# Four-layer conditional sequence model: the end of the last layer in two token halves, and the last layer's modulations in another block

**Profiler page.** The page is one execution under the profiler, slowest core; times in us unless marked ns, Lnnn a source line. Parts: engine busy times, 40 slices in busy tenths (PEclk is TensorE's granted clock), DMA queues, the critical chain, the costliest instruction groups (busy, mean ns, idle before and its releaser), DMA issues.

```text
span 4745.9 us, 83397 instructions
## 1 busy us (share of the span) xinstructions
PE 4452.3 (94%) x32864; PEld 3714.4 (78%) x32864; DVE 4158.2 (88%) x4039; ACT 4127.5 (87%) x6872; POOL 4005.6 (84%) x1078
## 2 busy tenths in 40 slices
PE   8989899899899998999999999999999999999997
PEld 5448788788778884458888888888888888888885
DVE  6658989989989986759999998999998999989995
ACT  3559899899899974569999999999999999999995
POOL 4439899889889984448999998999998999989995
PEclk8999999999999999999999999999999999999999
DMA  3001111111111121011121211211211212111110
GB/s 124 1 15 50 45 50 50 45 46 46 50 45 46 55 67 38 1 39 54 55 74 54 75 54 50 79 55 54 80 53 47 80 59 75 54 50 60 63 59 32
DMA packets 89812, 252.72 MB, mean 53 GB/s; under 512 B 12224, under 2 KB 25920, under 8 KB 89424
## 3 DMA queue, kind: packets, MB, share of 16 engines
q1 hardware_dynamic: 89424, 247.40, 15.2%
HBM read 243.70 MB, written 3.67 MB: 52 GB/s over the span
## 4 chain that ended last, share of the span: by engine, by line
PE 48%; ACT 20%; POOL 15%; DVE 9%; issue 7%; DVEq 0%; DMA 0%; POOLq 0%; SPq 0%; ACTq 0%
PE psum L944 12%; PE psum L728 10%; PE psum L930 9%; POOL work L2195 8%; PE psum L927 7%; ACT weights_c L1445 6%; PE psum L1040 5%; POOL weights_c L2195 5%; DVE work L1837 4%; ACT weights_c L1460 4%; ACT work L1445 3%; ACT work L1460 3%; DVE weights_c L1837 2%; PE psum L1116 1%; ACT L1239 1%
## 5 line engine op out<-in xcount | busy, mean ns | idle before, releaser
L2195 POOL TENSOR_TENSOR work<-work,weights_a 128x2048 f32<-128x2048 f32 x512 | 2332.3, 4577 | 239.4 <-DVE work L1837 237.3
L1837 DVE TENSOR_TENSOR_SCAN work<-weights_c,psum 128x512 f32<-128x512 f32 x1366 | 1571.9, 1201 | 112.0 <-PE psum L930 104.7
L944 PE MATMUL psum<-ident,work 128*128 128x128 f32 x8192 | 1240.9, 275 | 20.1 <-POOL work L2195 19.8
L2195 POOL TENSOR_TENSOR weights_c<-weights_c,weights_a 128x2048 f32<-128x2048 f32 x256 | 1167.7, 4578 | 70.3 <-DVE weights_c L1837 69.3
L1445 ACT ACTIVATE work<-work,decay 128x504 f32<-128x504 f32 x1366 | 963.8, 706 | 54.2 <-DVE weights_c L1837 26.4
L944 PEld LDWEIGHTS psum<-ident,work 128*128 128x128 f32 x8192 | 967.6, 142 | 32.6 <-POOL work L2195 31.7
L930 PE MATMUL psum<-ident,work 128*128 128x128 f32 x5464 | 937.9, 274 | 0.0
L1837 DVE TENSOR_TENSOR_SCAN work<-work,psum 128x512 f32<-128x512 f32 x682 | 791.0, 1201 | 45.1 <-PE psum L930 35.7
L1837 DVE TENSOR_TENSOR_SCAN weights_c<-work,psum 128x512 f32<-128x512 f32 x684 | 792.3, 1201 | 38.9 <-PE psum L930 33.2
L930 PE MATMUL psum<-ident,weights_c 128*128 128x128 f32 x3752 | 696.6, 275 | 0.0
L930 PEld LDWEIGHTS psum<-ident,work 128*128 128x128 f32 x5464 | 672.2, 143 | 0.0
(11 more groups left out here) (175 smaller groups left out, 6500.8 us busy)
## 6 DMA issues: line engine op xcount, KB each, us to landing
weights_a<-c_rows SPq DMA_DIRECT2D x384, 512.0 KB, 3.6
weights_c<-in_L_cond_fwd_in_w SPq DMA_DIRECT2D x8, 512.0 KB, 6.4
weights_c<-in_L_cond_fwd_xproj_w SPq DMA_DIRECT2D x4, 1024.0 KB, 7.8
weights_c<-in_L_cond_bwd_in_w SPq DMA_DIRECT2D x8, 512.0 KB, 5.9
weights_c<-in_L_cond_bwd_xproj_w SPq DMA_DIRECT2D x4, 1024.0 KB, 7.8
x_stream<-in_x_t SPq DMA_DIRECT2D x4, 512.0 KB, 8.5
weights_a<-in_L_cond_w SPq DMA_DIRECT2D x2, 1024.0 KB, 15.4
weights_a<-in_L_cond_W SPq DMA_DIRECT2D x2, 1024.0 KB, 8.4
```

The source lines that it names most:

```text
L944: last = nc.tensor.matmul(PS[:, t, j * P:(j + 1) * P], buf["ring"][s % RING][:, j, t * P:(t + 1) * P], IDENT[:, :], start=begins, stop=((s ...
L1837: v.tensor_tensor_scan(buf["ring"][s % RING][:, j, along], buf["decay"][q % DECAYS][:, along], PS[:, 4 + q % LOOKAHEAD, along], 0.0, ALU.mult,
L2195: g.tensor_tensor(state, state, buf["c"][:, s // 2 % 2, s % 2, :].unsqueeze(1).broadcast_to([P, DC, T]), ALU.mult).then_inc(ss["prod_ready ...
```

**Timings so far.**

| what | value |
|---|---|
| median of 3 runs | 4747.78 us (4743.54 to 4748.67) |
| profiled execution, its own time | 4748.14 us |
| its span in the profile | 4745.9 us |
| mean granted TensorE clock | 0.979 |
| busy: PE, DVE, ACT, POOL | 94%, 88%, 87%, 84% |
| HBM traffic | 52 GB/s over the span |

**Computes.**

```python
def _adaln(x, c, w, b):
    mod = (c @ w + b)[:, None, :]
    shift, scale, gate = jnp.split(mod, 3, axis=-1)
    mu = jnp.mean(x, axis=-1, keepdims=True)
    var = jnp.var(x, axis=-1, keepdims=True)
    normed = (x - mu) * jax.lax.rsqrt(var + EPS) * (1.0 + scale) + shift
    return (normed, gate)
...
    def step(hst, ins):
        dt_t, B_t, C_t, x_t = ins
        dA = jnp.exp(dt_t[:, :, None] * A)
        hst = hst * dA + (dt_t * x_t)[:, :, None] * B_t[:, None, :]
        y_t = jnp.einsum('bds,bs->bd', hst, C_t)
        return (hst, y_t)
...
    y = jnp.swapaxes(ys, 0, 1) + xs * Dskip
    return y * jax.nn.silu(z) @ out_w
h, gate = _adaln(x, c, adaln_mamba_w, adaln_mamba_b)
h_fwd = _ssm(h, fwd_in_w, ...)
h_bwd = jnp.flip(_ssm(jnp.flip(h, 1), bwd_in_w, ...), 1)
x = x + gate * (h_fwd + h_bwd)
h, gate = _adaln(x, c, adaln_mlp_w, adaln_mlp_b)
mlp_out = jax.nn.silu(h @ mlp_w1) * (h @ mlp_w2) @ mlp_w3
return x + gate * mlp_out
```

**Modification.** What follows the last scan is no longer made by the general jobs of pass RUNS. A function `finish` on each of the four compute engines does it in two halves of 256 tokens, each with PSUM banks of its own. The mean and the variance are summed over both feature chunks by two matmuls with the mean weights, where GpSimd added the chunks ahead of one matmul. The result is stored in two halves. The last two sites (layer 3) are made in the last round of layer 0 rather than in round 0, from weights that lie in another region, and GpSimd's wait in round 0, behind which layer 1's weights are loaded, is for six sites rather than eight. The zeroing of the first decay columns comes after the jobs of pass -1 on VectorE.

```diff
+SITES_AHEAD = 6
 def closes(r):
-    return r >= 2 and r % 2 == 0
+    return 2 <= r < RUNS and r % 2 == 0
...
+    pe += halves("ytb", "out", "mean", "var", "gate", "up", "down")
+    act += halves("yt", "square") + by_half("var", "rstd") + halves("silu_g")
+    dve += halves("yt", "ytb") + by_half("out", "x") + halves("mean", "normed", "up") + by_half("down", "end")
+    pool += halves("scaled", "h")
...
+                if s is SITES[SITES_AHEAD]:
+                    at = 11264
                 ADA[s["w"]] = region(WC, at, KC, n)
...
-            store(NBLK - 1, RUNS)
-            sp.wait_ge(dma_out, 16 * NBLK)
+            for i in range(2):
+                after("dve", f"end_{i}")
+                last = slice((NBLK - 1) * T + i * T // 2, (NBLK - 1) * T + (i + 1) * T // 2)
+                sp.dma_start(out.rearrange(kp, p=P)[:, :, last], X[:, :, last]).then_inc(dma_out, 16)
+            sp.wait_ge(dma_out, 16 * (NBLK + 1))
...
+                def finish():   # TensorE
...
+                    for i in range(2):
+                        made("act", f"yt_{i}")
+                        made("dve", f"yt_{i}")
...
+                                last = nc.tensor.transpose(PS[:, bank, at:at + P],
+                                                           YT3[:, 2 * i + t, j * P:(j + 1) * P], IDENT[:, :])
...
+                    for i in range(2):
+                        made("dve", f"ytb_{i}")
+                        products(f"out_{i}", (i,), [("dve", f"x_{i}")],
+                                 [(chunk(W3["out"], c), [YG[:, k, HALF[i]] for k in range(DC)]) for c in range(KC)])
+                    for i in range(2):
+                        made("dve", f"x_{i}")
+                        average(f"mean_{i}", 2 + i, [("dve", f"mean_{i}")],
+                                [X[:, k, b + i * T // 2:b + (i + 1) * T // 2] for k in range(KC)])
+                    for i in range(2):
+                        made("act", f"square_{i}")
+                        average(f"var_{i}", 4 + i, [("act", f"var_{i}")], [SQ_L[:, k, HALF[i]] for k in range(KC)])
+                    for name, w, banks, reader in (("gate", "w1", ((6, 7), (0, 1)), ("act", "silu_g")),
+                                                   ("up", "w2", ((2, 3), (4, 5)), ("dve", "up"))):
+                        for i in range(2):
+                            made("pool", f"h_{i}")
+                            products(f"{name}_{i}", banks[i], [(reader[0], f"{reader[1]}_{i}")],
+                                     [(chunk(WM3[w], j), [H3[:, k, HALF[i]] for k in range(KC)]) for j in range(DC)])
+                    for i in range(2):
+                        made("dve", f"up_{i}")
+                        products(f"down_{i}", (6 + i,), [("dve", f"end_{i}")],
+                                 [(chunk(WM3["w3"], c), [GLU_L[:, k, HALF[i]] for k in range(DC)]) for c in range(KC)])
...
+                pe.wait_ge(mods_done, len(SITES))
...
-                yield from beside(RUNS)
+                if l == 3:
+                    finish()
+                else:
+                    yield from beside(RUNS)
...
                         average("ln2_mean", 5, by("dve", "ln2_centred"), LN_A[1])
+                    if l == 0 and i == NBLK:
+                        site_sums(6, 4)
...
                         average("ln2_var", 7, by("act", "ln2_var"), LN_A[1])
+                    if l == 0 and i == NBLK:
+                        site_sums(7, 4)
...
-                    others(6)
...
-                    others(7)
...
+                def finish():   # ScalarE
...
+                    for i in range(2):
+                        made("dve", f"mean_{i}")
+                        f(SQ_L[:, :, HALF[i]], XC_L[:, :, HALF[i]], ACT.Square).then_inc(done(f"square_{i}"), 1)
+                    for i in range(2):
+                        made("pe", f"var_{i}")
+                        f(RSTD_L[:, HALF[i]], PS[:, 4 + i, 0:T // 2], ACT.Ln, bias=EPSC[:, 0:1]).then_inc(done(f"var_{i}"), 1)
+                        made("act", f"var_{i}")
+                        f(RSTD_L[:, HALF[i]], RSTD_L[:, HALF[i]], ACT.Exp, scale=-0.5).then_inc(done(f"rstd_{i}"), 1)
+                    tables(SILU)
+                    for i in range(2):
+                        made("pe", f"gate_{i}")
+                        f(SG_L[:, :, HALF[i]], bank_pair((6, 0)[i]), ACT.Silu).then_inc(done(f"silu_g_{i}"), 1)
...
+                yield from beside(-1)    # VectorE
                 for q in range(DECAYS):
                     zero_first(q)
-                yield from beside(-1)
...
                     if mlp:
+                        if l == 0 and i == NBLK:
+                            site_made(6, 4)
                         made("act", "ln2_square")
...
                                         ALU.add).then_inc(done("ln2_h"), 1)
+                    if l == 0 and i == NBLK:
+                        site_made(7, 4)
...
+                    def modulate(name, to, of, kind, op, i):   # GpSimd
...
+                    for i in range(2):
+                        made("act", f"square_{i}")
+                        modulate("scaled", XC_L, XC_L, SCALE, ALU.mult, i)
+                    for i in range(2):
+                        made("dve", f"normed_{i}")
+                        modulate("h", H3, XC_L, SHIFT, ALU.add, i)
...
-                        pool.wait_ge(mods_psum, len(SITES))
+                        pool.wait_ge(mods_psum, SITES_AHEAD)
```

More of the change, by code:

```diff
@@ L103, in pipe_jobs3 @@
     if normalises(r):
-        jobs += [("mean", 1, 3 if run else 12)]
+        jobs += [("mean", 1, 3)]
     if run:
@@ L111, in pipe_jobs3 @@
     if closes(r):
-        jobs += [("var", 1, 3 if run else 14)]
+        jobs += [("var", 1, 3)]
     if head:
@@ L120, in pipe_jobs3 @@
     if closes(r):
-        jobs += [("down0", DC, 5)] + ([] if head else [("down1", DC, 3)])
+        jobs += [("down0", DC, 5)]
     if head:
@@ L252, in pipe_steps3 @@
     pe, act, dve, pool = [], [], [], []
-    for r in range(-1, RUNS + 1):
+    for r in range(-1, RUNS):
         run, head = 0 <= r < RUNS, r < RUNS - 1
@@ L287, in pipe_steps3 @@
         if closes(r):
-            v += ["down0", "end0"] + ([] if head else ["down1", "end1"])
+            v += ["down0", "end0"]
         if head:
@@ L292, in pipe_steps3, with halves, by_half @@
             to += [f"{n}@{r}" for n in names]
+    def halves(*names):
+        return [f"{n}_{i}" for n in names for i in range(2)]
+    def by_half(*names):
+        return [f"{n}_{i}" for i in range(2) for n in names]
+    pe += halves("ytb", "out", "mean", "var", "gate", "up", "down")
+    act += halves("yt", "square") + by_half("var", "rstd") + halves("silu_g")
+    dve += halves("yt", "ytb") + by_half("out", "x") + halves("mean", "normed", "up") + by_half("down", "end")
+    pool += halves("scaled", "h")
     return pe, act, dve, pool
@@ L476, in build @@
         BCROW = region(WC, 14848, T)
+        HALF = [slice(0, T // 2), slice(T // 2, T)]
+        XC_L, SQ_L, RSTD_L = region(WORK, 5120, KC, T), region(WORK, 6144, KC, T), region(WORK, 7168, T)
+        SG_L, GLU_L = region(WORK, 9216, DC, T), region(WORK, 11264, DC, T)
         AHEAD[3] = dict(
@@ L906, in beside3 @@
                         yield from down(0, r)
-                        if not head:
-                            yield from down(1, r)
                     if head:
@@ L914, in pipeline, with products, average @@
                 beside = beside1 if l == 1 else beside3
+                def finish():
+                    b = (NBLK - 1) * T
+                    def products(name, banks, reads, groups):
+                        for bank in banks:
+                            claim(bank, *reads)
+                        n = len(groups) // len(banks)
+                        for g, (weights, moving) in enumerate(groups):
+                            at = g % n * T // 2
+                            for k in range(len(moving)):
+                                last = nc.tensor.matmul(PS[:, banks[g // n], at:at + T // 2], weights[k], moving[k],
+                                                        start=(k == 0), stop=(k == len(moving) - 1))
+                        last.then_inc(mine.sem(name), 1)
+                    def average(name, bank, reads, of):
+                        products(name, (bank,), reads, [([MEAN[:, :]] * KC, of)])
+                    for i in range(2):
+                        made("act", f"yt_{i}")
+                        made("dve", f"yt_{i}")
+                        for bank in (4 + 2 * i, 5 + 2 * i):
+                            claim(bank, ("dve", f"ytb_{i}"))
+                        for j in range(DC):
+                            bank = 4 + 2 * i + j // 2
+                            for t in range(2):
+                                at = (2 * (j % 2) + t) * P
+                                last = nc.tensor.transpose(PS[:, bank, at:at + P],
```

(75 more changed lines are left out.)

**Predicted.** It took the dependent chain after the last scan and layer 3's sums in round 0 as bounds: 4747.8 - 8.5 (tail) - 0.4 (store) - 4.5 (round 0) + 2 (last MLP) = 4736.4, rounded to 4736 us, range 4730 to 4742.

**Outcome.** The kernel needs nearly the same time, 0.40% less.

| what | before | after |
|---|---|---|
| median of 7 runs | 4749.18 us (4743.54 to 4749.92) | 4729.44 us (4722.78 to 4732.51) |
| ratio to before, 95% interval | | 0.9960 (0.9950 to 0.9969) |
| profiled execution, its own time | 4748.14 us | 4732.51 us |
| its span | 4745.9 us | 4730.7 us |
| granted TensorE clock, whole span | 0.979 | 0.982 |

The medians differ by 19.7 us. The profiled execution of the kernel after is the longest of its seven, so the two traces differ by only 15.2 us: 11.5 behind the last scan sum and 3.7 ahead of it.

A forecast was written before the change was run, and what follows sets the result against it.

The forecast's parts named there:

- the two forecast places: What follows the last scan, and the modulations: layer 3's sums leaving block 0 for layer 0's last MLP block.
- What bounds the tail: After the last scan sum: one 512-token chain runs engine after engine, PE idling 2.95 and 3.83 us around mean and variance.
- The tail's size: After the last scan sum: halves and dropped GpSimd additions save 8.5 us; gate, up and down stay at 23.3 us.
- the store: End of the kernel: storing the result in halves may land 0.4 us sooner.
- up to 10 us: Tail after the last scan: the gain if PE's clock stays up, instead of 8.5 us.
- the forecast's steps: Tail, output product to modulation in halves: gates start about 8 us earlier than 4718.0.
- The three half products on its chain: Tail's norm: mean of half 0, mean of half 1, variance of half 0, each charged 1.7 us.
- Leaving round 0: Layer 0's block 0: two groups of 24 matmuls (5.0 and 3.0 us) leave the chain, ACT's copies remain; about 4.5 us saved.
- The cost in the last MLP round: Layer 0's last MLP block: PE's idle time takes most moved sums, but busy DVE gets two more groups; 2 us lost.
- The strongest way to the other side: Not faster, 4750 us: lower clock through first half of gate and up (about 8 us), added sums costing full 6 us.

**Why the forecast had the direction and the places right, and the gain too small.**

The forecast was 4736 us with a range from 4730 to 4742; measured was 4729.4, just under the range. It had named 11.4 us of gain net of costs, from a median of 4747.8 us; 19.7 were measured, from 4749.2, in the two forecast places. With the new end of layer 3 alone the kernel took 4738.1 us (10.6 less), with the modulations alone moved 4739.9 (8.8 less). The main cause is that two chains of dependent steps became shorter, and that TensorE ran the matmuls in and behind both at its full clock. The clock is what the forecast had too small: it missed 2.3 us in the last products of layer 3, and it charged a loss of 2 us in layer 0's last MLP, where the traces show a gain of about 3.

**What bounds the tail.** Right. After the last scan sum one chain of dependent steps ran, with TensorE idle 2.95, 3.83 and 4.69 us around the norm. In halves the idle stretches are 0.65, 0.18 and 1.66 us.

**The tail's size: 8.5 us forecast, 10.9 measured, and the store 0.4 against 0.6.** The term that failed is the clock. The forecast charged 1.7 us for each half mean or variance, as at half clock, and left gate, up and down at 23.3 us. The halves leave so little idle time that the granted clock stayed at 1.00 where it had been 0.59: a half mean or variance took 1.03 to 1.13 us, and gate to down 21.0. It had named this case with "up to 10 us", still without the 2.3 us in the MLP.

Ahead of the gates the forecast's steps gave 8.0 us and 8.6 were measured, which is partly luck. The three half products on its chain were some 1.8 us too long in all, but it put the mean of the second half right behind that of the first, where the chain has VectorE's gating and addition of 1.41 us between the output product and that mean.

The old kernel with otherwise useless matmuls in the three idle stretches, and nothing else changed, needed 46.6 us from the last sum to the last addition instead of 50.8. That shows 4.1 us of clock. With GpSimd's two additions replaced by a second matmul as well it was 45.7 us, and with the halves 39.9. The tail's gain is therefore about 4.1 us clock, 0.9 us additions and, as the remainder, 5.8 us for the halves and their overlap, in this order of taking them.

The Trainium skill, page "TensorE: Matmul & The Clock Gate", section "Part 1: The HAM clock gate", says that the array's clock is halved when the array has been idle and restored by sustained work. The traces agree, with 0.59 granted over an idle norm and 1.00 over the same norm filled.

**Leaving round 0: 4.5 us forecast, 6.2 measured over traces.** Right in mechanism: in layer 0's first round two sums stood on the chain, and what takes their place is the wait for ACT's 1.03 us copy. The size came from one trace whose clock had recovered before the last sum; against that trace alone the gain is 3.7 and 4.3 us. In four of six traces with the old round 0 it had not recovered, and both sums cost 4.96 us there. The Trainium skill says in the same section that the monitor does not start with the kernel, so the same code can meet the clock's rise at another instruction from run to run. The stretch of 27.2 and 30.5 us under one and the same code agrees.

**The cost in the last MLP round: 2 us forecast as a loss.** Wrong, and the largest miss. The two sums take 2.76 us each inside PE's idle time and cost nothing. Of VectorE's groups (0.47 and 0.20 us each) the first delays the variance product by 0.85 us: it waits 1.20 us, against 0.35 in the old kernel with the same number of matmuls there and no work added on VectorE. The clock gives back more. From the next block's first projection to the first scan input the traces with moved sites are 3.5 us shorter on the mean. All of it lies behind the start of the MLP's up products, which take 14.00 us in both traces with the sites moved and 16.02 to 17.00 in the six traces with all sites in round 0. The granted clock from 290 to 300 us is 1.00, where the others have 0.58 to 0.88.

**What stays open.** Why the clock holds in that stretch. As many 32-column matmuls put in the same two places of the old kernel gave 0.9996 (0.9987 to 1.0005) of its time, and in its trace the clock fell all the same. So the sums' PE work does not hold it by itself, but the filled kernel also kept its slow round 0 (30.4 us), and reached the stretch some microseconds later. Two traces with moved sites are too few to exclude that these two met a lucky position. The 8.8 us of the modulations alone are measured over eleven runs. Their places are read from two traces against six, 6.2 us in round 0 and 3.5 in the last round, which is 0.9 too much in all; the first is explained by what stands on the chain, and of the second only the matmuls that became faster are known.

**The strongest way to the other side**, a lower clock into gate and up and 6 us for the added sums, did not occur: the clock was at 1.00 from the norm to the down product, and the sums were free on TensorE.

**What to carry to other kernels.**

A chain of short dependent steps around an idle TensorE costs twice: the wait, and the slower matmuls behind it. Halving the tile paid 5.8 us by shorter steps and overlap, and the clock another 4.1 us, so the following dense products belong in the sum as well, at the duration they have at full clock. Where one trace shows TensorE's clock changing in the middle of the stretch in question, take its durations at both levels as the range, since other runs of the same kernel have the change elsewhere.

**What was unexpected of the hardware.**

- The same round 0 took 27.2 us in two traces and 30.4 to 30.6 in four, with no difference in the code of that stretch; only the place where the granted clock rose differed.
- Matmuls of 256 columns ran at the same rate for each column as those of 512: 32 instructions in 7.14 us against 16 in 7.13, with twice as many weight loads.
- In the whole-tile tail, 2.01 us of idle time ahead of the gates went with a fall of the clock in one trace (gate and up 15.67 us) and without one in another (13.97 us).
